# Routing on VectorE in other places, paced fills, tiles of 122 and 120 columns, value products scaled after four scores

## The diff under test

The tiles in which the probabilities are transposed (and the values made) begin with widths 122 and 120 in place of 121 and 121. The eight fills wait for other scores, and the first loads of router rows stand ahead of the sixth fill in place of the eighth. On VectorE the scaling of a product follows all four scores of a group; the norms, the router's dot products and the choice of experts stand in other places, and TensorE's and ScalarE's orders follow in the even bodies. The last block's rows are added with fewer steps between the last result and its transfer, and SyncE in place of GpSimd waits for the last addition.

```diff
-TT = 121
+TT = 122
-TILES = [(0, 121), (121, 121), (242, 120), (362, 120), (482, 120), (602, 120)]
+TILES = [(0, 122), (122, 120), (242, 120), (362, 120), (482, 120), (602, 120)]
+FILL_AFTER = (1, 3, 5, 7, 9, H + 1, H + 3, H + 5)
...
         for e in range(E):
-            pool.wait_ge(scored, 11 * e // 4 + 1)
-            if e == E - 1:
+            pool.wait_ge(scored, FILL_AFTER[e])
+            if FILL_AFTER[e] == H + 1:
                 for k in range(ROUTER_SLOTS):
                     load_router(k)
...
@@ TensorE, body
             transpose_probs(b, 6)
+            values(b, 2)
+            transpose_probs(b, 7)
+            count_pairs(b, t)
             if odd:
-                values(b, 2)
-                transpose_probs(b, 7)
-                count_pairs(b, t)
                 keys(b, n, 1, 1)
             else:
                 name = "Q01" if b < B - 2 else "Q"
                 queries(b, name, QUERY_TILES[name])
-                transpose_probs(b, 7)
-                count_pairs(b, t)
-                values(b, 2)
             keys(b, n, 2, 1)
...
@@ VectorE
         def scored_around(b, g, body, of, at):
-            score(b, g, range(HQ // 2))
+            score(b, g)
             scale_o(body, of, at)
-            score(b, g, range(HQ // 2, HQ))
...
@@ VectorE, body
             recips(b, 0)
+            if b + 2 < B:
+                norm_in(b + 2)
             residual(b, t)
             residual_add(b, t)
             values_out(b, odd, 4)
+            norm_out(t)
             values_out(b, odd, 5)
 
             scored_around(b, 1, b, b, 0)
             keys_low(b, b, 3, 1)
-            norm_out(t)
+            dots(t, (0,))
             if b + 2 < B:
-                norm_in(b + 2)
+                ln_apply(0, b + 2, x_ln[:], xn[:], xn_ready)
+            recips(b, 1)
...
             scored_around(b, 2, b, b, 1)
             keys_low(b, n, 2, 0)
+            dots(t, (3, 4))
             recips(b, 2)
-            dots(t, (3, 4))
             values_out(b, 1 - odd, 1)
             dots(t, (5, 6, 7))
             biased(t)
             less_max(t)
             keys_low(b, n, *((1, 0) if odd else (0, 1)))
-            choose(t)
             keys_low(b, n, 0 if odd else 1, 1)
 
             scored_around(b, 3, b, b, 2)
             keys_low(b, n, 3, 0)
+            choose(t)
             recips(b, 3)
-            if odd:
-                values_out(b, 1 - odd, 2)
-            else:
-                queries_low(b, "Q01" if b < B - 2 else "Q")
+            values_out(b, 1 - odd, 2)
             place(b, t)
...
             if odd:
                 keys_low(b, n, 1, 1)
             else:
-                values_out(b, 1 - odd, 2)
+                queries_low(b, "Q01" if b < B - 2 else "Q")
             keys_low(b, n, 2, 1)
...
@@ GpSimd, the experts
         def add_rows(n):
+            pool.wait_ge(carried_step, 2 * n + 2)
+            go()
+            pool.wait_ge(rows_added, 16 * (NSMALL + TPB * n))
+            go()
             for t in range(TPB):
-                pool.wait_ge(carried_step, 2 * n + 2)
-                go()
                 pool.wait_ge(y_weighed, NSMALL + TPB * n + t + 1)
-
-                pool.wait_ge(rows_added, 16 * (NSMALL + TPB * n))
-                go()
+                if not isinstance(n, int):
+                    go()
                 nc.gpsimd.indirect_dma_start(
...
```

More of the change, by code:

```diff
@@ L208 @@
              "A1", "K20", "V1", "XT", "K01", "K11",
-             "A2", "K30", "Q01", "CNT", "V2", "K21")
+             "A2", "K30", "V2", "CNT", "Q01", "K21")
 ODD_BODY = ("A3", "V3", "Y", "V4", "V5",
@@ L1025, in last_body @@
             attend(b, b, odd, 2)
+            early_first(6, FRONT)
+            early_first(6, BACK)
+            transpose_probs(b, 6)
             router_logits(b, t)
-            early_first(6, FRONT)
-            transpose_probs(b, 6)
-            early_first(6, BACK)
             early_first(7, FRONT)
+            early_first(7, BACK)
             transpose_probs(b, 7)
-            early_first(7, BACK)
             count_pairs(b, t)
@@ L1227, in body @@
             copy_probs(b, 0)
+            if b + 2 < B:
+                rstd_start(0, b + 2)
             copy_probs(b, 1)
@@ L1243, in body @@
                 ctx_high(n, 3)
-                if b + 2 < B:
-                    rstd_start(0, b + 2)
                 second_copy(t)
@@ L1278, in body @@
             copy_probs(b, 6)
+            copy_probs(b, 7)
             if odd:
-                copy_probs(b, 7)
                 keys_high(b, n, 1, 1)
@@ L1750, in body @@
             keys_low(b, b, 3, 1)
-            norm_out(t)
+            dots(t, (0,))
             if b + 2 < B:
-                norm_in(b + 2)
+                ln_apply(0, b + 2, x_ln[:], xn[:], xn_ready)
+            recips(b, 1)
             if odd:
                 queries_low(b, "Q23")
-                recips(b, 1)
                 ctx_low(n, 2)
                 ctx_low(n, 3)
-                dots(t, (0,))
-                if b + 2 < B:
-                    ln_apply(0, b + 2, x_ln[:], xn[:], xn_ready)
+                dots(t, (1,))
                 values_out(b, 1 - odd, 0)
-                dots(t, (1, 2))
+                dots(t, (2,))
                 keys_low(b, n, 0, 0)
             else:
-                recips(b, 1)
                 values_out(b, 1 - odd, 0)
@@ L1837, in last_body @@
             logits_less_max(b, t)
+            early_raw(3)
             recips(b, 3)
             choose(t)
-            early_raw(3)
             place(b, t)
@@ L2171, in on_sync @@
         loads(NBIG - 1, False)
+        sp.wait_ge(rows_added, 16 * (NSMALL + TPB * NBIG))
     def on_gpsimd(pool):
@@ L2251, in on_gpsimd @@
         add_rows(NBIG - 1)
-        pool.wait_ge(rows_added, 16 * (NSMALL + TPB * NBIG))
     first_bank, second_bank, turned_bank, small_xt_bank = banks[0:2], banks[2:4], banks[4:6], banks[6]
```

## The program it belongs to

```python
q = (hidden_states @ Wq.T + bq).reshape(B, N, H, D).transpose(0, 2, 1, 3)
k = (encoder_hidden_states @ Wk.T + bk).reshape(B, T, H, D).transpose(0, 2, 1, 3)
v = (encoder_hidden_states @ Wv.T + bv).reshape(B, T, H, D).transpose(0, 2, 1, 3)
scores = jnp.einsum('bhnd,bhtd->bhnt', q, k) * scale + attention_mask[:, None, :, :]
attn = jax.nn.softmax(scores, axis=-1)
out = jnp.einsum('bhnt,bhtd->bhnd', attn, v)
...
x = x + jnp.tanh(g_xattn[0]) * _L0_xattn_ref(_layernorm(x, axis=-1), ctx_1024, mask_BxSxS2_ff0, ...)
gate_weights = jax.nn.softmax(x @ gate_w + gate_b, axis=-1)
topk_vals, topk_idx = jax.lax.top_k(gate_weights, TOP_K)
h = jax.nn.gelu(jnp.einsum('bse,neh->bsnh', x, w1) + b1, approximate=False)
h = jax.nn.gelu(jnp.einsum('bsnh,nhk->bsnk', h, w2) + b2, approximate=False)
expert_out = jnp.einsum('bsnh,nhe->bsne', h, w3) + b3
...
x = x + jnp.tanh(g_ffn[0]) * _L0_ffn_ref(_layernorm(x, axis=-1), ...)
```

## The kernel as it stood

| what | value |
|---|---|
| time, median of 3 runs | 1777.09 us (1776.73 to 1777.8) |
| the profiled execution: time, span | 1776.47 us, 1774.7 us |
| TensorE busy | 1731.3 us, 98% of the span |
| VectorE, ScalarE, GpSimd busy | 69%, 53%, 10% |
| TensorE busy from 180 to 840 us, by 60 us | 57.99 to 59.11 us |
| TensorE busy from 84 to 100 us | 12.26 of 16 us, busy share of DMA 0.96 |
| granted clock of TensorE, 84 to 100, 100 to 124, 124 to 130 us | 1.00, 0.93, 1.00 |
| TensorE busy in the experts, 1230 to 1752 us | 521.65 of 522 us |

### One profiled run, no edit

One profiled execution on the slowest core, in us unless ns is written; L12 is line 12 of the kernel. 1 busy time (PEld: TensorE's weight loads), 2 busy tenths in 40 slices (PEclk: granted clock), 3 DMA queues, 4 the chain that ended last, 5 costly groups with the idle time before them and its releaser, 6 DMA issues. The chain is left out here.

```text
span 1774.7 us, 40395 instructions
## 1 busy us (share of the span) xinstructions
PE 1731.3 (98%) x15462; PEld 1524.7 (86%) x15462; DVE 1215.7 (69%) x2807; ACT 932.3 (53%) x1652; POOL 180.4 (10%) x271
## 2 busy tenths in 40 slices
PE   9989999999999999999999999999999999999997
PEld 8878888888888888888888777877899999999996
DVE  6566777677677767776775456556677777777773
ACT  4645655555555556554654435445555555555551
POOL 1111110111011001101100010000000101001000
PEclk9999999999999999999999999999999999999999
DMA  7992222222132222222215289998666666776661
GB/s 258 381 317 72 80 82 62 82 71 80 54 89 83 63 71 80 85 69 71 76 29 171 78 287 395 365 351 302 215 212 214 209 217 219 219 219 219 212 202 36
DMA packets 128189, 292.72 MB, mean 165 GB/s; under 512 B 19619, under 2 KB 42851, under 8 KB 128048
## 3 DMA queue, kind: packets, MB, share of 16 engines
q1 hardware_dynamic: 104624, 225.46, 38.0%
q0 software_dynamic: 23424, 65.30, 12.4%
HBM read 244.04 MB, written 46.66 MB: 164 GB/s over the span
## 5 line engine op out<-in xcount | busy, mean ns | idle before, releaser
L1138 ACT ACTIVATE probs<-probs,neg_max 100x726 f32<-100x726 f32 x256 | 229.1, 896 | 199.9 <-DVE neg_max L1463 199.9
L1463 DVE CUSTOM_DVE_ANT_0 probs<-bank_rows,mask_sb 100x726 f32<-100x726 f32 x256 | 222.8, 908 | 27.0 <-PE bank_rows L779 21.0
L2542 DVE TENSOR_TENSOR w_low<-stage,w_high 128x1024 fp32r<-128x1024 f32 x176 | 213.4, 1223 | 36.4 <-ACT w_high L2446 35.9
L2446 ACT ACTIVATE w_high<-stage 128x1024 fp32r<-128x1024 f32 x176 | 183.8, 1057 | 34.5 <-DMA stage<-in_L_ffn_w 34.2
L2298 PE MATMUL bank_rows<-h_high,w_high 128*128 128x256 f32 x704 | 196.5, 279 | 0.0
L2298 PE MATMUL bank_rows<-h_low,w_high 128*128 128x256 f32 x704 | 196.5, 279 | 0.0
L2298 PE MATMUL bank_rows<-h_high,w_low 128*128 128x256 f32 x704 | 196.5, 279 | 0.0
L2469 ACT ACTIVATE gelu<-bank_rows,biases 128x256 f32<-128x256 f32 x176 | 82.4, 475 | 215.3 <-PE bank_rows L2298 182.3
L791 PEld LDWEIGHTS bank_rows<-ident,probs 100*120 100x120 f32 (+1 forms) x1536 | 155.8, 157 | 35.7 <-ACT probs L1138 26.1
L791 PE MATMUL bank_rows<-ident,probs 100*120 100x100 f32 (+1 forms) x1536 | 166.4, 258 | 18.2 <-ACT probs L1138 18.1
L1144 ACT ACTIVATE p_t<-bank_rows 121x1200 f32<-121x1200 f32 x128 | 149.0, 1164 | 60.5 <-PE bank_rows L791 60.4
(11 more groups left out here) (245 smaller groups left out, 3876.7 us busy)
## 6 DMA issues: line engine op xcount, KB each, us to landing
stage<-in_L_ffn_w SPq DMA_DIRECT2D x240, 512.0 KB, 4.5
plain_w<-in_L_ffn_w SPq DMA_DIRECT2D x15, 2048.0 KB, 12.2
expert_in_rows<-filling POOLq DMA_DIRECT2D x8, 3341.0 KB, 22.0
router_rows<-in_gate_rows POOLq DMA_DIRECT2D x112, 200.0 KB, 3.6
ctx_raw<-in_ctx SPq DMA_DIRECT2D x16, 720.0 KB, 4.7
ctx_raw<-in_ctx SPq DMA_DIRECT2D x15, 724.0 KB, 4.5
xs_sb<-expert_in_rows SPq DMA_DIRECT2D x11, 514.0 KB, 5.1
b_sb<-in_L_ffn_b SPq DMA_DIRECT2D x19, 256.0 KB
```

What stands on the lines that cost most here:

```text
L1138: nc.scalar.activation(p, p, ACT.Exp, bias=neg_max[:, h:h + 1], scale=-1.0, accum_out=exp_sum[:, h:h + 1]).then_inc(probs_ready, 1)
L1463: nc.vector.tensor_tensor_reduce(out=pieces(probs[:, q, :]), in0=slots_of(q)[0:S, :, 0:PIECE], in1=pieces(mask_sb[:]), scale=-1.0, scalar= ...
L2446: nc.scalar.activation(hi, src, ACT.Copy).then_inc(chunk_hi[which], 1)
L2542: nc.vector.tensor_tensor(lo, src, hi.bitcast(F32), ALU.subtract).then_inc(chunk_lo[which], 1)
```

## Expected

TensorE, busy 98% of the span, was taken to bound the kernel. Savings of about 9 us (transposes), 6 (mask stall), 5 (steady waits) and 0.5 (end), said as 20 us, gave 1757 us, with 8 chances in 10 for 1750 to 1767.

## Timing with the edit

New time over old: 0.9829, so faster.

The changed kernel takes 1746.76 us (median of 4 runs, 1746.21 to 1747.14) against 1777.09 us: the ratio is 0.9829, with a 95% interval of 0.9812 to 0.9846. That is 30.3 us less, and 3.2 us under the range that was forecast.

The account below looks back on a forecast made before the run.

Parts of the forecast that it names:

- The steady waits: TensorE's 14.8 us of waits, 11.3 for exponentials late behind VectorE's choice of experts; moving the choice was to save 5 us.
- The mask: Start of the second body: mask transfer queued behind the fills; new fills leave it a gap, counted as 6 us saved.
- The tiles: Transposes in attention: if 122 columns behave as 120, each former 121-column tile gives back some 18 ns, about 9 us.
- The end: End of the kernel, at the experts: a fraction of a microsecond saved, counted as 0.5 us.
- The scaling behind four scores: VectorE's scaling of a product in each group: speeds only the second pair of heads, which seldom binds; no size given.
- The other side: Slower case: late counts, queries and choices cost 1.5 us in each of 14 bodies, 122 columns slow; about 1792 us; slower: 0.04.

## Afterwards

### Why the prediction was wrong

The kernel became 30.3 us faster, 1746.76 us, where 1757 us with a range of 1750 to 1767 us was forecast. The main cause is the new order of the work in the bodies, VectorE's above all, by which VectorE starts on a group's scores 0.2 us after they are done in place of 1.05 to 1.37 us: with the orders of VectorE, ScalarE and TensorE put back alone the kernel took 1770.25 us, 23.5 us more. Point by point:

- **The steady waits: the step that failed.** Forecast were 5 us of the 14.8 us that the waits of TensorE showed from 140 to 900 us, and the 11.3 us of them that were waits for exponentials were all put down to VectorE still choosing experts. The orders were worth 23.5 us, and all of those waits went. That a late VectorE delays the exponentials, and these the transposes, was right; the term was mis-sized for three reasons. First, the choice of experts is only a part: in the kernel before, six of the 19 waits for exponentials, 3.7 of the 11.3 us, stand in the third group of the odd bodies, ahead of which VectorE had both norms and the first dot products. With the choice alone put back the kernel took 8.6 us more, with both norms and the first dot products put back 6.9 us. The 8 us left belong to the rest of the orders, TensorE's and ScalarE's included, which was not run alone; most of it lies in the last group of the even bodies (16.26 us with all orders put back, 15.14 with the choice alone, 14.63 in the changed kernel), where TensorE waits for the queries' low part again (2.4 us in six waits). Second, the idle time shown was taken for the whole cost: with both norms and the first dot products put back six waits of 3.7 us in all made six groups 6.8 us longer, as idle time counts from a modelled end and stretched steps show none. Third, the forecast set two thirds aside for new waits, which hardly came in the steady bodies.
- **The mask: the sign was wrong.** 6 us were counted for a stall of 4.49 us on TensorE and its loss of clock. That wait did shrink (5.53 to 2.20 us on VectorE, 4.49 to 1.16 on TensorE), but the last fill went out 6 us later, the router rows that wait for all fills came later still, and TensorE stood 6.81 us for them. With the old pacing put into the changed kernel the fourth body began at 213.5 in place of 219.0 us: the new one costs 5.5 us. The forecast looked at the one transfer that had queued behind the fills, and not at the one that waits for their end.
- **The tiles: right.** About 9 us were forecast, from 18 ns of step in each tile of 121 columns. With the tiles put back alone the groups became 0.11 to 0.16 us longer, some 9 us in 64; the time rose by only 6.75 us, and in the profiled executions some 3 us less were lost to the clock with them back.
- **The end: too small.** 0.5 us were forecast and 3.0 measured: 0.55 us between the last result and its transfer, as thought, and 2.45 us because SyncE and not GpSimd waits for the last addition, which was not counted at all.
- **The scaling behind four scores: right in the total, not in the parts.** Said was that it seldom binds. Put back alone it cost 1.2 us, within its runs' spread, but the last groups became 0.33 us longer and the first ones 0.17 and 0.34 us shorter: its place counts in both, and the two nearly cancel.
- **The other side** (late counts and queries of the even bodies cost 1.5 us a body, and 122 columns load as slowly as 121) did not come. The first group of the odd bodies, whose scores wait for those queries, takes 16.17 us against 16.02, and 16.00 with the scaling alone put back.

The parts put back add up: 23.5 and 6.75 us gained, 5.5 lost to the pacing and 3.0 gained at the end make 27.75 of 30.3 us. The 2.6 us left are not settled: the scaling may hold 1.2 of them, and the last body's order, which changed too, was put back in no run. The forecast's terms (9, 6, 5 and 0.5 us, together 20.5, said as 20) came within 10 us of the total by luck: the orders were set 18.5 us too low and the fills 11.5 us too high, and the two errors ran against each other.

By the Trainium skill, TensorE: Matmul & The Clock Gate, section LDWEIGHTS (loading the stationary operand), a load's time follows from its columns. By it an estimate for 121 columns is 101 ns and for 122 is 102 ns. The trace differs: 184 ns for 121 and 138 ns for 122 columns of float32, and the measurement decides.

### What to carry to other kernels

In a chain over several engines, look at when the engine in the middle starts after its input is there, group by group, and at the step from start to start on the engine that bounds; the idle time shown is less than what a late start costs. Work that has slack belongs behind the step that the bound engine waits for. When transfers are paced anew, follow every wait that hangs on the last of them, not only the one that was seen to suffer.

### What was not expected of the hardware

- In the transposes of the probabilities, loads of 121 columns of float32 took 184 ns, those of 122 took 138 and those of 120 took 137, and each slow one cost TensorE about 18 ns of step. Other transposes of 100 rows load 128 columns in 138 to 141 ns, so more columns are not slower as such. 121 is the only odd width among them, and why it is slow is not shown.
- In the wait of 6.81 us the granted clock fell to 1.2 GHz while TensorE stood idle and stayed there for 5.9 us of work behind it; after the wait of 4.49 us it fell when TensorE was at work again, for 3.4 us. An estimated loss of 3.0 us against 1.7: the smaller part of the difference between the two stalls, of which the waits themselves are 2.3 us. With the old fills in the changed kernel a wait of 3.18 us was followed by 6.4 us of work at 1.2 GHz, so the longer wait did not bring the greater loss.
- The wait for the last indirect transfer on GpSimd, in place of SyncE, lengthened the stretch from the end of that transfer's issue to the end of the span from 5.92 to 8.37 us.
